# Attention with expert passes: six argument buffers, projections inside the first iteration, expert passes begun at step 20, and sums of halves in the balanced experts

## The edit

In `balanced_experts` the reduction over eight expert outputs becomes three additions of halves: 4 x 128 columns, then 2 x 128, then 128, for both sequences in turn. In `attention_and_experts`:

- six argument buffers instead of four, counted through all iterations;
- loops over pairs and iterations are written out;
- only the first pair's projection stands ahead of iteration 0; the other three are placed in it, from steps 2, 12 and 22;
- expert passes of tile n begin at step 20 of iteration n+1, at intervals of 1.5 steps, and end in iteration n+2, where step 24 adds the result to h;
- several other steps are set anew (turning of scores, attend, routing, softmax shares).

The core of the diff (VectorE's stream; the streams of ScalarE and TensorE are changed alike):

```diff
@@ balanced_experts, VectorE @@
                     for s in S:
+                        y = YW[s][:, 8 * (c % 2):8 * (c % 2) + 8, :]
                         dve.wait_ge(yw_sb.sem, yw_sb.at(i, 2 * c + s + 1))
                         dve.wait_ge(yw_act.sem, yw_act.at(i, 2 * c + s + 1))
-                        nc.vector.tensor_reduce(YR[s][:, c * D:(c + 1) * D], YW[s][:, 8 * (c % 2):8 * (c % 2) + 8, :].rearrange("p e d -> p d e"),
-                                                AX.X, ALU.add).then_inc(yr_sb.sem, 1)
+                        nc.vector.tensor_tensor(y[:, 0:4, :], y[:, 0:4, :], y[:, 4:8, :], ALU.add).then_inc(four_sb.sem, 1)
+                    for s in S:
...
+                        dve.wait_ge(four_sb.sem, four_sb.at(i, 2 * c + s + 1))
+                        nc.vector.tensor_tensor(y[:, 0:2, :], y[:, 0:2, :], y[:, 2:4, :], ALU.add).then_inc(two_sb.sem, 1)
+                    for s in S:
...
+                        dve.wait_ge(two_sb.sem, two_sb.at(i, 2 * c + s + 1))
+                        nc.vector.tensor_tensor(YR[s][:, c * D:(c + 1) * D], y[:, 0, :], y[:, 1, :], ALU.add).then_inc(yr_sb.sem, 1)
@@ attention_and_experts @@
-    NBUF = 4
+    NBUF = 6
...
-    ARG = [m.KM[n // 2][:, 4 * (n % 2):4 * (n % 2) + 4, :] for n in range(NBUF)]
+    more = ctx.sb("aa_args", [P, 8, T])
+    ARGS = [t[:, 4 * half:4 * half + 4, :] for t in (m.KM[0], m.KM[1], more) for half in range(2)]
+    ARG = lambda n, step: ARGS[(n * CS + step) % NBUF]
+    PROJ = (2, 12, 22)
...
-    begin = lambda u: 8 * u // 5
-    TANH, MUL, TURN, COPY, DOWN = 2, 4, 3, 5, 5
+    START = 20
+    begin = lambda u: START + 3 * u // 2
+    TANH, MUL, TURN, COPY, DOWN, FINISH = 2, 6, 4, 6, 7, 24
...
-    NORM, TURN_X, COPY_X, ROUTE, LOGITS, E2, EXP, SHARES = 13, 15, 16, 17, 21, 22, 26, 28
+    LATE_EXP, LATE_TURN, LATE_W, ATTEND, ATTENDED = 2, 3, 9, 5, 12
+    NORM, TURN_X, COPY_X, ROUTE, LOGITS, E2, EXP, SHARES = 13, 12, 13, 15, 21, 22, 18, 25
+    TURN_S, EARLY_W = KS + 5, 27
...
@@ VectorE @@
-                if step >= NBUF or has(n, 1):
+                if n * CS + step >= NBUF:
                     dve.wait_ge(used.sem, used.at(n, step - NBUF + 1))
...
+            def project(i, step):
+                if step == 0:
+                    norm.vector_stats(dve, i, norm.pair(i))
+                    norm.vector_aggr(dve, i)
+                if step == 2:
+                    dve.wait_ge(xa_kept.sem, xa_kept.at(i - 1, 32))
+                    dve.wait_ge(xt_ps.sem, xt_ps.at(i - 1, 2))
+                    norm.vector_scale(dve, i, norm.pair(i), XN)
+
+            def iteration(n, i, before, attention=True):
 
                 for step in range(CS):
-                    if before is not None and step == 7:
+                    if n == 0:
+                        for k in range(len(PROJ)):
+                            project(k + 1, step - PROJ[k])
+                    if n >= 2 and step == FINISH:
+                        finish(n - 2)
+                    if before is not None and step == LATE_W:
                         weights(n - 1, 1)
-                    if before is not None and step == 11:
+                    if before is not None and step == ATTENDED:
                         attended(n - 1, before)
                     if attention:
-                        if step == 23:
+                        if step == EARLY_W:
                             weights(n, 0)
                         arguments(n, i, step)
-                    if behind is not None:
-                        units(n - 2, behind, step)
+                    if n >= 2:
+                        units(n - 2, CS + step)
                     if before is not None:
                         route(n - 1, before, step)
+                        units(n - 1, step)
 
             norm.vector(dve, 0, norm.pair(0), XN)
-            with dve.Fori(0, PAIRS) as i:
...
-            iteration(0, 0, None, None)
...
-            with dve.Fori(1, PAIRS) as i:
...
+            for n in range(COUNT):
+                if n % NC_ == 0:
+                    dve.wait_ge(kq_sb.sem, kq_sb.at(n // NC_, 2))
...
+                iteration(n, n // NC_, tile_of(n - 1) if n >= 1 else None)
+            iteration(COUNT, None, tile_of(COUNT - 1), attention=False)
             for step in range(CS):
-                units(COUNT - 1, tile_of(COUNT - 1), step)
+                units(COUNT - 1, CS + step)
+            finish(COUNT - 1)
```

More of the change, by code:

```diff
@@ L1113, in balanced_experts @@
     y_ps, yw_sb, yr_sb, h_sb = sig("y_ps", 8), sig("yw_sb", 8), sig("yr_sb", 8), sig("h_sb", 2)
+    four_sb, two_sb = sig("four_sb", 8), sig("two_sb", 8)
     with nc.Block() as block:
@@ L1412, in has @@
     def has(n, back):
-        return not isinstance(n, int) or n >= back
+        return n >= back
     def begun(t, lag):
@@ L1422, in paired @@
         return [u // 2 for u in begun(t, lag) if u % 2]
-    assert begin(NU - 1) + DOWN + 2 < CS
-    NORM, TURN_X, COPY_X, ROUTE, LOGITS, E2, EXP, SHARES = 13, 15, 16, 17, 21, 22, 26, 28
+    assert begin(NU - 1) + DOWN + 5 < CS + FINISH < CS + begin(0) + MUL
+    LATE_EXP, LATE_TURN, LATE_W, ATTEND, ATTENDED = 2, 3, 9, 5, 12
+    NORM, TURN_X, COPY_X, ROUTE, LOGITS, E2, EXP, SHARES = 13, 12, 13, 15, 21, 22, 18, 25
+    TURN_S, EARLY_W = KS + 5, 27
     COUNT = PAIRS * NC_
@@ L1441, in _ @@
             sp.wait_ge(ones_in.sem, 1)
-            with sp.Fori(0, PAIRS) as i:
+            for i in range(PAIRS):
                 for s in S:
                     sp.wait_ge(norm.ready.sem, norm.ready.at(i, s + 1))
-                    sp.dma_start(XA[:, bass.ds((2 * i + s) * NC_, NC_), 0:D], XN[s][:, :, :]).then_inc(xa_kept.sem, 16)
+                    sp.dma_start(XA[:, (2 * i + s) * NC_:(2 * i + s + 1) * NC_, 0:D], XN[s][:, :, :]).then_inc(xa_kept.sem, 16)
             sp.dma_start(wgu[:, :, :].rearrange("p e n -> p (e n)"), m.dram["wgu"]).then_inc(wgu_in, 16)
@@ L1452, in _ @@
             nc.gpsimd.memset(zero[:, :], 0.0).then_inc(zeroed.sem, 1)
[L1453 to L1456, removed]
+            for i in range(PAIRS):
+                norm.gpsimd(pool, i)
+            for n in range(COUNT):
                 norm2.gpsimd(pool, n)
@@ L1467, in arguments @@
                     q = query(n, step, cc)
-                    last = nc.vector.tensor_scalar(ARG[step % NBUF][:, cc, :], KU[:, bass.ds(i * T, T)], q, None, ALU.add)
+                    last = nc.vector.tensor_scalar(ARG(n, step)[:, cc, :], KU[:, i * T:(i + 1) * T], q, None, ALU.add)
                 last.then_inc(arg.sem, 1)
@@ L1517, in route, with units @@
                     dve.wait_ge(w_sb.sem, w_sb.at(j, 1))
-            def units(j, tile, step):
+            def units(j, step):
                 for u in begun(step, MUL):
@@ L1528, in units @@
                                                    ALU.mult, ALU.mult).then_inc(ac_sb.sem, 1)
[L1529 to L1535, removed]
@@ L1537, in iteration, with finish @@
-            def iteration(n, i, before, behind, attention=True):
-                for step in range(CS):
-                    if before is not None and step == 7:
+            def finish(j):
+                dve.wait_ge(y_ps.sem, y_ps.at(j, 1))
+                for s in S:
+                    h = m.h[:, tile_of(j) + s * NC_, :]
+                    last = nc.vector.tensor_tensor(h, h, OUT[:, s * D:(s + 1) * D], ALU.add)
+                last.then_inc(h_sb.sem, 1)
+                dve.wait_ge(h_sb.sem, h_sb.at(j, 1))
@@ L1560, in _ @@
-            dve.wait_ge(kq_sb.sem, 2 * PAIRS)
-            dve.wait_ge(norm.ready.sem, 2 * (PAIRS + 1))
-            dve.wait_ge(m.loaded["ramp"], 16)
-            iteration(0, 0, None, None)
-            iteration(1, 0, tile_of(0), None)
-            iteration(2, 0, tile_of(1), tile_of(0))
-            iteration(3, 0, tile_of(2), tile_of(1))
-            with dve.Fori(1, PAIRS) as i:
-                for c in range(NC_):
-                    tile = [i * (2 * NC_) + tile_of(c + NC_ - back) - 2 * NC_ for back in (1, 2)]
-                    iteration(i * NC_ + c, i, tile[0], tile[1])
@@ L1571, in _ @@
-            iteration(COUNT, None, tile_of(COUNT - 1), tile_of(COUNT - 2), attention=False)
+            dve.wait_ge(m.loaded["ramp"], 16)
+            for n in range(COUNT):
+                if n % NC_ == 0:
+                    dve.wait_ge(kq_sb.sem, kq_sb.at(n // NC_, 2))
+                if n == 1:
+                    dve.wait_ge(norm.ready.sem, 2 * PAIRS)
+                    dve.wait_ge(xa_kept.sem, 32 * PAIRS)
+                    dve.wait_ge(xt_ps.sem, 2 * PAIRS)
+                iteration(n, n // NC_, tile_of(n - 1) if n >= 1 else None)
@@ L1599, in units, with tanh @@
                     nc.scalar.activation(TH(u), GU(u)[:, 0:H], ACT.Tanh, scale=0.5).then_inc(th_sb.sem, 1)
+            def tanh(n, i, step):
+                if step in BIASED:
+                    if n * CS + step >= NBUF:
+                        act.wait_ge(used.sem, used.at(n, step - NBUF + 1))
```

(77 more changed lines are left out.)

2 lines of the change are left out of this document (added).

## The computation

```python
def _L1_ffn_ref(x, gate_weight, experts):        # "balanced experts"; E = 8, m = n // 8
    gates = _sinkhorn(einsum('bhnd,hde->bhne', xh, gate_weight))
    vals, idx = top_k(gates^T, m)                # each expert picks m tokens
    outputs = einsum('ebhmi,ehio->ebhmo', routed, expert_w) * gate_values
    return scat(idx, outputs)                    # put back to the tokens

def _L2_attn_ref(x, Wx, Wt, bt, Wa, ba):         # additive attention, 64 hidden units
    k = x @ Wx
    q = x @ Wt
    h = tanh(q[:, :, None, :] + k[:, None, :, :] + bt)
    e = exp(einsum('bijq,qo->bij', h, Wa) + ba[0])
    a = e / (sum(e, axis=-1, keepdims=True) + 1e-7)
    return einsum('bij,bjd->bid', a, x)

def _L2_ffn_ref(x, router_w, w_gate, w_up, w_down):   # 8 experts, top 2, H = 256
    topk_w = softmax(top_k(x @ router_w.T, 2))
    y = einsum('esh,ehd->esd', silu(x @ w_gate) * (x @ w_up), w_down)
    return einsum('esd,se->sd', y, dense_w)

h = h + _L1_ffn_ref(_layernorm(h), ...)
h = h + _L2_attn_ref(_layernorm(h), ...)
h = h + _L2_ffn_ref(_layernorm(h), ...)
```

## The kernel as it stood

| | |
|---|---|
| time, median of 3 runs | 2525.1 us (2524.28 to 2525.49) |
| profiled execution, its own time | 2518.53 us |
| its span | 2516.9 us |
| TensorE, matmul | 1933.6 us (77%) |
| VectorE | 1834.2 us (73%) |
| ScalarE | 1387.5 us (55%) |
| GpSimd | 286.6 us (11%) |

### Profiler output for the unedited kernel

One profiled execution on the slowest core, in us unless ns is written; L12 is line 12 of the kernel. 1 busy time (PEld: TensorE's weight loads), 2 busy tenths in 40 slices (PEclk: granted clock), 3 DMA queues, 4 the chain that ended last, 5 costly groups with the idle time before them and its releaser, 6 DMA issues. The chain is left out here.

```text
span 2516.9 us, 37608 instructions
## 1 busy us (share of the span) xinstructions
PE 1933.6 (77%) x11848; PEld 949.0 (38%) x11848; DVE 1834.2 (73%) x4965; ACT 1387.5 (55%) x1659; POOL 286.6 (11%) x336
## 2 busy tenths in 40 slices
PE   6898696886375579999888999888899968641873
PEld 3566253665131013333332333333333533230752
DVE  4665445665698789999888899989999667663444
ACT  1222211221044999999998999989999521010420
POOL 5000111001001000000000000000000000047256
PEclk9899798886587989999999999999999989855986
DMA  6100300001002000000000000000000000031632
GB/s 191 67 1 1 120 0 19 1 1 51 0 25 86 1 1 1 1 1 1 1 1 2 2 1 1 1 2 1 1 1 2 1 6 0 1 156 49 188 103 77
DMA packets 51331, 73.56 MB, mean 29 GB/s; under 512 B 8128, under 2 KB 36304, under 8 KB 50384
## 3 DMA queue, kind: packets, MB, share of 16 engines
q1 hardware_dynamic: 42128, 44.06, 5.2%
q0 software_dynamic: 8736, 23.10, 3.1%
q10 hardware_dynamic: 288, 4.19, 0.4%
HBM read 39.87 MB, written 23.07 MB: 25 GB/s over the span
## 5 line engine op out<-in xcount | busy, mean ns | idle before, releaser
L1610 ACT ACTIVATE KM<-KM 128x2048 f32<-128x2048 f32 x464 | 876.4, 1930 | 59.7 <-DVE KM L1468 59.2
L1468 DVE TENSOR_SCALAR KM<-big 128x512 f32 (+1 forms) x1856 | 759.0, 480 | 26.8 <-PE bank L1704 9.0
L1704 PE MATMUL bank<-KM,w_a_wa 128*32 128x512 f32 x4096 | 557.0, 620 | 153.6 <-ACT KM L1610 130.6
L184 POOL TENSOR_TENSOR nrstd<-nrstd,minus_half 128x4 f32<-128x4 f32 (+1 forms) x86 | 84.8, 997 | 1842.8 <-DVE nrstd L161 1842.6
L1704 PEld LDWEIGHTS bank<-KM,w_a_wa 128*32 128x32 f32 x4096 | 82.6, 109 | 512.8 <-ACT KM L1610 390.8
L1695 PE MATMUL bank<-rf_wgu,XT 128*128 128x512 f32 x512 | 272.5, 616 | 0.0
L1527 DVE SCALAR_TENSOR_TENSOR t512b<-ST,rf_w,bank 128x256 f32<-128x256 f32 x256 | 123.0, 481 | 15.9
L1523 DVE SCALAR_TENSOR_TENSOR ST<-ST,bank 128x256 f32<-128x256 f32 x256 | 106.5, 416 | 30.3 <-ACT ST L1599 28.2
L1606 ACT ACTIVATE KM<-big 128x512 f32 (+1 forms) x192 | 124.3, 758 | 0.0
L1599 ACT ACTIVATE ST<-bank 128x256 f32<-128x256 f32 x256 | 103.6, 405 | 27.6 <-PE bank L1695 27.6
L1695 PEld LDWEIGHTS bank<-rf_wgu,XT 128*128 128x128 f32 x512 | 78.6, 192 | 67.5 <-issue 67.4
(11 more groups left out here) (363 smaller groups left out, 2856.0 us busy)
## 6 DMA issues: line engine op xcount, KB each, us to landing
queues<-zeros SPq DMA_DIRECT2D x1, 8192.0 KB, 24.6
KM<-queues SPq DMA_DIRECT2D x32, 256.0 KB, 2.9
results<-KM POOLq DMA_DIRECT2D x32, 256.0 KB, 2.8
KM<-in_task_W ACTq DMA_DIRECT2D x2, 2048.0 KB, 10.9
big<-XN SPq DMA_DIRECT2D x16, 256.0 KB, 2.7
w<-in_w SPq DMA_DIRECT2D x1, 4096.0 KB, 12.9
big<-in_w_pairs SPq DMA_DIRECT2D x1, 4096.0 KB, 22.1
big<-XT SPq DMA_DIRECT2D x8, 256.0 KB, 2.3
```

The lines of the kernel that those rows point to most:

```text
L184: self.nc.gpsimd.tensor_tensor(self.m.nrstd[s][:, 0:self.tiles], self.m.nrstd[s][:, 0:self.tiles], self.m.minus_half[:, 0:self.tiles], ALU ...
L1468: last = nc.vector.tensor_scalar(ARG[step % NBUF][:, cc, :], KU[:, bass.ds(i * T, T)], q, None, ALU.add)
L1610: nc.scalar.activation(ARG[step % NBUF], ARG[step % NBUF], ACT.Tanh).then_inc(th.sem, 1)
L1704: last = nc.tensor.matmul(m.bank[g][32 * cc:32 * cc + 32, :], w["a_wa"][:, 30 - 2 * k:62 - 2 * k], ARG[step % NBUF][:, cc, :], start=k == ...
```

## Timing with the edit

The kernel now needs 2.8% less time.

The changed kernel took 2452.6 us (median of 8 runs, 2449.71 to 2454.98) against 2524.92 us before: ratio 0.9717, 95% interval 0.9706 to 0.9727, 72 us faster. The profiled execution took 2448.41 us, its span is 2446.7 us.

What follows compares the result with a forecast made beforehand. ScalarE was taken to set the pace in attention, VectorE just behind, and VectorE to limit the balanced experts. Terms of 17, 9, 9 and 26 us, together 61 us off 2524.92 us, gave 2464 us, range 2445 to 2492.

Steps and rivals of the forecast that it cites:

- the sums of halves: Balanced experts, VectorE: additions replace reductions, 1.25 us in each of 16 rounds, 20 us, some taken back: 17 us.
- the projections: Attention's start: begins about 16 us earlier; three pairs within iteration 0 cost ScalarE some 7 us: net 9 us.
- the tail: After the last tanh: 59 us become about 46; half a round under attention costs ScalarE 4 us: net 9.
- six buffers with written-out loops: Attention: bursts of expert and routing work on one engine starve ScalarE less; 26 of 59.2 us come back.
- VectorE's own work: Attention: about 70 us per iteration against ScalarE's 70 and pace 73, so not all 59.2 us can return.
- The rival way: Attention: new steps make one engine wait at a fixed place, 6 us in 15 iterations: 2580 us; chance of slower 0.05.

## Looking back

### Why the prediction was right in its total and wrong in two of its terms

The forecast was 2464 us, within 2445 to 2492; measured were 2452.6 us. It added four terms: 17 us for the sums of halves, 9 for the projections, 9 for the tail, 26 for six buffers with written-out loops. The total was 11 us short. That it came so close is in part luck: the projections brought nothing, and the last term was too small by more than that.

**The main cause.** The largest piece, about 31 of the 72 us, comes from the new step numbers on six argument buffers. In the profiles iterations 2 to 15 of attention took 1032.7 us before, 1013.1 us in the changed kernel with the step numbers and the four buffers of before, and 994.5 us after. The first 19.6 us of this are told under the written-out loops. The last 18.6 us are the steps' and the buffers' together; the steps also make the tail 12 us shorter, but with too few buffers they lose more than that. With the step numbers of before, the kernel took 2487.6 us with four buffers and 2484.7 with six. With the new numbers it took 2608.8 us with four, 2510.6 with five and 2452.6 with six.

The mechanism is where VectorE, which writes the arguments, stands still. Its stream also holds copies of scores and sums that TensorE makes; before, these stood two or three steps behind TensorE's own step, and an engine passes nothing that waits. VectorE had hardly anything in hand: an argument was written on average 1.2 us before its tanh started, and for 378 of 435 tanhs no further one was written. So its stops reached ScalarE. With six buffers and all old steps VectorE waited 70.9 us at those places and ScalarE 44.4 us for arguments. Moving VectorE's places alone back, to five or six steps behind TensorE's, left 8.7 and 5.1 us of these waits, and the kernel took 2452.1 us, all that the change reached, with expert passes and routing still at their old steps. VectorE was no further ahead in it (1.6 us) and waited only 7.6 us for a free buffer; whether it needs the fifth and sixth, no run shows. The change removes the same stops (places six or seven steps behind TensorE's) and also lets VectorE run ahead, 6.2 us on average. Its new steps on TensorE and ScalarE count on that lead, and this is what takes six buffers: VectorE waited 26.2 us for a free buffer with six, 118.8 with five and 223.6 with four.

**"Bursts of expert and routing work starve ScalarE less with two more buffers: 26 us."** This step named the wrong agent. Two more buffers alone left iterations 2 to 15 as they were, 1013.1 us, and iteration 0, with the projections in it, took 5.0 us longer. The size came out low too, 38 us in these iterations with the loops in it. That not more could come back rested on VectorE's own work, put at about 70 us an iteration; in the profile of before it was busy 1033.7 us in sixteen iterations, 65 in each. From the first to the last tanh ScalarE's waits added up to 59.9 of 1157.9 us before and to 30 of 1135.7 us after, with 7.6 us more work in the second (busy 1099.4 and 1107.0 us); with the projections taken out again the piece was 1118.5 us.

**"The other three projections cost ScalarE 7 us in iteration 0 and VectorE's 15 us are covered: net 9 us."** This failed. The first tanh does come 17.0 us sooner after the stage's start (13.6 against 30.6 us), but iteration 0 took 17.1 us longer (77.3 against 60.2). With all projections ahead again the kernel took 2448.5 us, no slower than the change: its first tanh came 12.6 us later and the piece up to the last was 17.2 us shorter. ScalarE's 7 us of copies were seen; that it would wait at them for TensorE and for its first arguments, 10 us in iteration 0, was not. A quarter of the earlier start needs no interleaving: in that kernel, with all four projections ahead but written out, the first tanh came after 26.2 us.

**"The tail is shorter by half a round, net 9 us."** The tail shrank from 62.8 to 50.9 us, near the 13 us forecast for it, and ScalarE was busy inside attention 4.0 us longer than in the kernel with late expert passes and VectorE's places moved (1107.0 against 1103.0 us), as forecast. But it also stood idle there 4.8 us longer (28.7 against 23.9), so that attention in the latter, whose tail is 63.0 us, was 8.8 us shorter and the stage in all only 3.0 us longer. The two differ in other steps too; as far as they show it, the half round is mostly moved, not saved.

**"Additions instead of a reduction: 20 us less some taken back, 17 us."** Right. Undone alone, the kernel took 16.4 us more; in the profile a round went from 4.8 to 3.5 us. The forecast's own figures (3.73 us less 2.42) give 1.3 us a round and 21 us in all, where it wrote 1.25 and 20.

**The rival way** that the prediction priced, an engine waiting at a fixed place in each of 15 iterations that six buffers would not cover, is what the new steps do with fewer than six: ScalarE waits for the normalized tile that TensorE turns and for the input of an exponential, together 8.6 us an iteration with four. Six did cover it: 7.3 us at the first place in all iterations together, none at the second.

**Written-out loops.** About 20 us lie between the kernel before and the one with four buffers and old steps (2526.1 against 2487.6 us, of which the sums are 16 to 20). The loops were not put back alone in any run, but the profiles place these 20 us in the iterations that ran in the loop over pairs: iterations 4 to 15 took 887.5 us before and 868.3 us in that kernel, iterations 2 and 3, written out in both, 145.2 and 144.8 us. TensorE's granted clock does not account for it: of iterations 4 to 14, those of before in which it was 1.00 of full took 73.1 to 76.2 us, and all of the other kernel's 72.4 to 72.6. The trace of before shows candidates, on VectorE's arguments:

```profile
L1468 DVEq FUSED_REGOPS  x1395: 46/57/117, 1075.9 to 1959.2; - x200
...
  issue: 6.6, 2
```

1395 register operations of 57 ns (median) in its sequencer, all behind the written-out first four iterations, and two stops of 3.3 us with nothing to wait for. They fall near 1370 and 1670 us, where the loop over pairs returns, and ScalarE is idle for 7.3 and 6.9 us in the iterations that begin there, where the others in the loop have 3.3 to 3.8. The changed kernel shows neither. How the 19 us divide between the two is not shown. By the Trainium skill, "Runtime: NRT & Kernel Launch", section Instruction fetch mechanics, a taken branch to a target outside the fetched pages stops the engine for a fetch; the two stops agree with it.

### What to carry to other kernels

More buffers between two engines help only if no engine's in-order stream stops where it takes another engine's product. List, for each such place, how many steps it stands behind the other engine's step; here two or three steps cost 33 us against five or six. An engine that is barely ahead passes each of its stops on, so look at these places before adding buffers: here two more buffers alone brought 3 us, within the spread. Places where another engine takes this one's product at an earlier step number need the reverse, a lead that the buffers must allow; so where such steps are set, buffer count and step numbers are changed together (with four buffers the new steps cost 121 us). Work moved under a saturated engine from ahead of it or behind it is worth only what it does not cost that engine there.

### What the runs showed of the hardware

A reduction of 1024 elements read 512 bytes apart took 1.89 us (median of 32) on VectorE, where one of 512 adjacent elements in the same stage (a single one, on 64 partitions) took 0.68 us. At the rate of adjacent elements 1024 would take some 1.2 us, counting 1 ns an element (an estimate from additions in this stage, 0.42 us for 256 columns and 0.68 us for 512). Three additions over 512, 256 and 128 columns took 1.14 us in step (3.48 us a round less 1.20 for two products, halved). That wide steps in SBUF slow an access is in keeping with the Trainium skill, "SBUF — State Buffer", section "Door 1: The DMA port swizzle", which counts 16 bytes to a line and names a penalty for every new line; no run here changed the layout alone.
